# Another accumulator bank for the right half of the last two feed-forward tiles, and the last tile stored in two halves

### What does this kernel compute?

```python
x = x + _L0_xattn_ref(_layernorm(x), ctx, ...)   # channel gates from a top-k mask
x = x + _L0_ffn_ref(_layernorm(x), A, B, Wr, br) # low-rank experts
x = x + _L1_xattn_ref(_layernorm(x), ctx)        # softmax(x ctx^T) ctx
x = x + _L1_ffn_ref(_layernorm(x), W_base, b_base, W_router, A_stack, B_stack)

def _L1_ffn_ref(x, W_base, b_base, W_router, A_stack, B_stack):
...
    probs = jax.nn.softmax(xf @ W_router.T, axis=-1)
    topk_p, topk_i = jax.lax.top_k(probs, 2)
    topk_p = topk_p / jnp.sum(topk_p, axis=-1, keepdims=True)
    combine = jnp.sum(jax.nn.one_hot(topk_i, 8) * topk_p[..., None], axis=1)
    h = jnp.einsum('nd,erd->ner', xf, A_stack) * combine[..., None]
    lora_out = jnp.einsum('ner,eor->no', h, B_stack) * 2.0
    out = xf @ W_base.T + b_base + lora_out
```

### What does the change do?

For tiles 14 and 15 the right half of the base product, with its rise and its addition, uses the bank of L0 (which is also Q0's) in place of F1. The first matmul of that half waits until all attention additions are done (`q_added`, 32) and, for tile 15, until tile 14's right half has been added; it no longer waits for the addition of its own tile's left half. The left half of tile 15 waits for the left addition of tile 14, where it waited for the right one. Tile 15 is stored in two column halves, each after its own addition.

```diff
         F0, L0, L1, F1, Q0, Q1 = (bank[i % 3] for i in range(6))
 
+        LAST_F = NT - 2
+
+        def f1(k):
+            return F1 if k < LAST_F else L0
+
...
+            def store_half(t, half):
+                sp.wait_ge(f_added, 2 * t + half + 1)
+                cols = slice(half * HALF, (half + 1) * HALF)
+                sp.dma_start(out[t][:, cols], resid[:, t, cols]).then_inc(f_stored, 16)
...
                 if there(n - 3):
-                    store(n - 3)
+                    if n - 3 < NT - 1:
+                        store(n - 3)
+                    else:
+                        store_half(n - 3, 0)
+                        store_half(n - 3, 1)
...
-            sp.wait_ge(f_stored, 16 * NT)
+            sp.wait_ge(f_stored, 16 * NT + 16)
...
             def base_right(k, part, *free):
                 since(pe, *free)
-                base(k % 2, F1, right, range(part * DC // 2, (part + 1) * DC // 2))
+                base(k % 2, f1(k), right, range(part * DC // 2, (part + 1) * DC // 2))
 
             def rise_right(k):
-                rise(1, F1, right, f_low_hi, f_low_lo, False).then_inc(f_full, 1)
+                rise(1, f1(k), right, f_low_hi, f_low_lo, False).then_inc(f_full, 1)
...
                 if F:
-                    base_left(k, (f_added, 2 * k))
+                    base_left(k, (f_added, 2 * k if k <= LAST_F else 2 * k - 1))
...
                 if F:
-                    base_right(k, 0, (f_added, 2 * k + 1))
+                    if k < LAST_F:
+                        base_right(k, 0, (f_added, 2 * k + 1))
+                    else:
+                        base_right(k, 0, (q_added, 2 * NT), (f_added, 2 * k if k > LAST_F else 0))
...
             def add_ffn_right(k):
-                add(k, 1, F1, 1.0 / WS, f_full, f_added)
+                add(k, 1, f1(k), 1.0 / WS, f_full, f_added)
```

### What does the profiler show before the change?

How to read it: one execution, slowest core, us unless ns; L and a number is a source line. 1 busy time by engine, 2 the same in 40 slices (tenths; PEclk the granted TensorE clock), 3 DMA queues, 4 the chain that set the end, 5 groups by cost and what they waited for, 6 DMA issues and landing times.

```text
span 645.5 us, 10413 instructions
## 1 busy us (share of the span) xinstructions
PE 499.9 (77%) x3202; PEld 343.0 (53%) x3202; DVE 484.1 (75%) x1546; ACT 415.3 (64%) x1054; POOL 210.6 (33%) x268
## 2 busy tenths in 40 slices
PE   4444746663565333677999999999999999999996
PEld 4444746563565233444565666556566655665542
DVE  2867979996989956887787887787788777656341
ACT  4999989998999876766456654654665454323210
POOL 1203614632635351142422622422433325212220
PEclk9556656657655655698999999999999999999999
DMA  8334373033116589459588587596595694664220
GB/s 298 132 130 88 77 163 130 8 128 131 65 68 173 106 186 215 97 126 207 121 189 165 156 176 168 140 182 178 114 227 135 143 167 103 138 120 99 65 62 36
DMA packets 182483, 87.36 MB, mean 135 GB/s; under 512 B 170753, under 2 KB 170753, under 8 KB 182417
## 3 DMA queue, kind: packets, MB, share of 16 engines
q1 hardware_dynamic: 182272, 86.09, 56.8%
q10 hardware_dynamic: 144, 0.52, 0.3%
HBM read 40.45 MB, written 8.39 MB: 76 GB/s over the span
## 4 chain that ended last, share of the span: by engine, by line
PE 46%; DVE 6%; SPq 6%; DMA 3%; issue 1%; ACT 1%; POOL 0%; ACTq 0%; DVEq 0%; POOLq 0%
PE pair_ps L1044 31%; PE bank L1044 8%; PE l_small L1044 3%; DVE turned_ps L1770 2%; DVE resid L1777 2%; PE q_small L1044 2%; SPq L1229 2%; PE turned_ps L1383 1%; SPq L1106 1%; SPq L1232 1%; SPq L1110 1%; DMA nl_lo<-nl_lr 1%; DMA nl_hi<-nl_hr 1%; DMA nf_lo<-nf_lr 1%; DMA nq_lo<-nq_lr 1%
## 5 line engine op out<-in xcount | busy, mean ns | idle before, releaser
L340 ACT ACTIVATE compared<-keys,lower 128x256 bf16<-128x256 f32 x256 | 126.1, 494 | 10.0 <-DVE lower L743 5.9
L1044 PE MATMUL pair_ps<-base_hi,nf_hi 128*128 128x512 f16 x256 | 97.6, 381 | 2.6 <-DVE resid L1693 2.6
L1044 PE MATMUL pair_ps<-base_lo,nf_hi 128*128 128x512 f16 x256 | 97.4, 380 | 0.0
L1044 PE MATMUL pair_ps<-base_hi,nf_lo 128*128 128x512 f16 x256 | 97.3, 380 | 0.0
L588 PE MATMUL sums_ps<-ones,xn 128*128 128x1 f32 x256 | 55.7, 352 | 33.8 <-DVEq L887 26.3
L588 PEld LDWEIGHTS sums_ps<-ones,xn 128*128 128x128 f32 x256 | 55.2, 332 | 34.6 <-issue 27.1
L1310 POOL TENSOR_TENSOR resid<-resid,bias_bc 128x1024 f32<-128x1024 f32 x16 | 37.7, 2357 | 63.5 <-ACT turned_ps L1097 63.5
L340 ACT ACTIVATION_READ_ACCUMULATOR compared<-keys,lower 128x1 f32 x256 | 47.8, 187 | 0.0
L1567 ACT ACTIVATE gate<-mask,coef,dcoef 128x128 f32<-128x128 uint8 x120 | 47.5, 482 | 0.0
L1081 POOL TENSOR_SCALAR nf_ve<-nf_mv 128x1 f32<-128x1 f32 x16 | 3.7, 229 | 122.7 <-DVE nf_mv L1076 122.6
L1044 PEld LDWEIGHTS pair_ps<-base_hi,nf_hi 128*128 128x128 f16 x256 | 25.2, 98 | 30.6 <-DVE resid L1693 4.1
(11 more groups left out here) (292 smaller groups left out, 1454.3 us busy)
## 6 DMA issues: line engine op xcount, KB each, us to landing
x_in<-in_x_dram SPq DMA_DIRECT2D x16, 512.0 KB, 4.2
x_in<-in_ctx_dram SPq DMA_DIRECT2D x16, 512.0 KB, 4.3
resid<-in_x_dram SPq DMA_DIRECT2D x16, 512.0 KB, 4.3
out_dram<-resid SPq DMA_DIRECT2D x16, 512.0 KB, 3.0
c_in<-in_ctx_dram SPq DMA_DIRECT2D x15, 512.0 KB, 6.5
c_in<-in_L_ffn_W_base_dram SPq DMA_DIRECT2D x4, 512.0 KB, 6.6
keys<-in_L_ffn_W_base_dram SPq DMA_DIRECT2D x4, 512.0 KB, 5.1
c_in<-in_ctx_dram ACTq DMA_DIRECT2D x1, 512.0 KB, 4.6
```

Of the source, the lines that this page charges most:

```text
L340: last = act.activation(compared[b % 2][:, u, :], keys[b % 3][:, u, :], ACT.Sign, bias=lower[b % 3][:, u:u + 1], accum_out=signs[b % 3][:, ...
L1044: last = pe.matmul(acc, w, m, start=(first and n == 0), stop=(final and n == len(pairs) - 1))
```

### How long did it take before?

| what | before |
|---|---|
| median of 3 runs | 645.79 us (644.7 to 647.37) |
| time of the profiled execution | 647.32 us |
| its span | 645.5 us |
| PE busy | 499.9 us (77%) |
| DVE busy | 484.1 us (75%) |
| ACT busy | 415.3 us (64%) |
| mean granted TensorE clock | 0.822 |
| PE in the chain that ended last | 46% |

### What happened to the run time?

Change in run time: -0.56%.

The changed kernel took 641.76 us as the median of five runs (641.22 to 643.38), against 645.79 us before, also over five runs. The ratio is 0.9944 with a 95% interval of 0.9924 to 0.9963: about 4 us, or 0.56%, faster. In twelve later runs it took 643.49 us against 645.75 us for the kernel before, a ratio of 0.9963 (0.9947 to 0.9978). The profiled executions have spans of 645.5 us before and 641.6 us after.

The account below looks back on a forecast made before the run. In the last two tiles the prediction took the chain of waits to run almost wholly through TensorE. Two holes of 1.0 us and 0.8 us from the store sum to 2.8 us: 645.8 - 2.8 = 643.0 us, range 641.5 to 644.8.

Parts of the forecast that it names:

- The wait as the hole: Last two tiles: the right half's first matmul waits for VectorE's 0.70 us addition; removing this gives about 1.0 us per tile.
- The rival put at 646.5 us: Half store lands no earlier than a whole one, holes return as a low-rank product wait; no chance of its own given.
- The bank is free in time: New bank for the right halves: the wait for the last attention product ends near 612.4 us, well before it is needed.
- The store: Last tile's store at the end: left half goes out some 6 us earlier, and halving the bytes saves 0.8 us.
- The prediction's condition: Last store: the 0.8 us saving holds if packets of half the size move at the same rate.
- The sum: Whole kernel: 1.0 + 1.0 + 0.8 = 2.8 us off 645.8 us gives 643.0 us, or 0.43%.
- The likeliest class: Whole time: within 0.5% 0.64, faster by over 0.5% 0.33, slower by over 0.5% 0.03.

### Why was the prediction right, and where one term was off?

**The main cause.** The kernel became faster because in the last two tiles TensorE no longer waits, between the left and the right half of the output columns, for VectorE's 0.70 us addition of the left half: the right half is accumulated in another PSUM bank, which the addition does not read. From the last matmul of the left half to the first of the right it was 1.25 and 1.23 us and is now 0.22 and 0.21 us, so 2.05 us come from there. The smaller last store brings 0.57 us more, from the start of the last addition to the end of the span (3.70 us before, 3.13 us after). Both together are 2.6 us, 0.41%. With the bank change alone the kernel took 643.73 us against 645.94 us, a ratio of 0.9969 (0.9951 to 0.9988), in line with 2.05 us or 0.32%. In the changed kernel with the old wait put back, the matmul waited 0.95 and 0.94 us again, and from tile 14's last three left matmuls to the last addition it took 22.96 us, as against 22.81 us in the kernel before and 20.74 us in the changed one. The time was 645.48 us against 645.94 us (ratio 0.9987, 0.9971 to 1.0002). With the store by halves alone the kernel took 644.73 us against 645.94 us (ratio 0.9982, 0.9964 to 1.0000); that interval is too wide to size 0.57 us, but its trace has 3.08 us in the last stretch, as the three other traces with the halved store have 3.13 to 3.18 us and the three with the whole one 3.70 to 3.78 us.

**The wait as the hole: right.** The prediction read the holes as one wait each, worth about 1.0 us, and both on the path that sets the end. They measured 1.03 and 1.02 us. Nothing took them back later. The rival put at 646.5 us, a new wait at the low-rank product, did not come: TensorE's two waits for the low-rank result total 1.4 us in the last two tiles, before and after, and there is no other wait. The size had to be read from the starts of the matmuls. The idle time that the timeline prints in front of the waiting matmul is 0.86 us, less than what was won. The profile ends a matmul 0.38 us after its start, while in an unbroken row the next one starts 0.22 us after it: 0.86 + 0.38 - 0.22 = 1.02 us. The Trainium skill, Perfetto Trace Analysis, section "Matmuls" under "Optimizing Tensor Performance", asks for independent matmul groups to rotate through different PSUM banks, so that the evacuation of one overlaps the matmuls of the next; the trace agrees, with the addition at 618.67 to 619.36 beside matmuls that run on in the other bank. With the new bank and the old wait together both holes stayed, so here the other bank gives nothing while the wait is left in.

**The bank is free in time: right.** The prediction had the wait for the last attention product end well before the bank is needed. The last attention addition ends at 611.12 us and the first write of the new bank comes at 618.39 us, 7.3 us later. That addition reads another bank; the one that reads the new bank ends at 609.90 us already, so even the wait as written is later than it has to be.

**The store: right in kind, too large in size.** The left half's store went out early, as foreseen: it was issued at 633.43 us, 5.8 us ahead of the right half's at 639.19. For the saving the prediction took 0.8 us, half of the 1.6 us in which it let the bytes of the whole store move. This is the term that was mis-sized, and the mistake is a count: it says eleven slices of 0.15 us, but the view shows nine with bytes in them, 1.35 us, and half of that is 0.68 us. The first and the last slice are moreover only partly filled. The bytes give a better figure: 0.52 MB at the 410 GB/s of a full slice are 1.28 us, and half of that is 0.64 us. Measured, the landing went from 2.6 to 2.0 us, and the stretch from the last addition to the end from 3.70 to 3.13 us, so 0.57 us, with the spans known to 0.1 us. The prediction's condition, that packets of half the size move at the same rate, held roughly: the full slices show 341 to 410 GB/s with a mean of 379, against 382 to 437 with a mean of 410. About 1.3 us of either landing do not depend on the bytes (2.6 - 1.28, and 2.0 - 0.69 for 0.26 MB at 379 GB/s), so that halving once more could give at most another 0.35 us, an estimate from these rows. The Trainium skill, DMA: Bandwidth & Descriptors, section "Anatomy of one DMA — SWDGE (gpsimd) path", splits the time of a DMA issued on GpSimd's path into a fixed part of about 2.0 us and bytes at 436 GB/s. The stores here are issued by SyncE, so only the second part is set beside them: for the 262,144 bytes saved it makes 0.60 us, an estimate by that page, and the measured 0.57 us agrees. The fixed part came out nearer 1.3 us in these stores, and for them the measurement decides.

**The sum: 643.0 us forecast, 641.76 us measured, and why they differ.** The forecast gain was 2.8 us, the traces give 2.6 us for the same stretches, and the first median showed 4.0 us. The rest stands ahead of the last two steps: 1.26 us of the two traces' difference, 1.1 of it arising between 239 and 250 us, where both kernels do the same. Up to the point where tile 14's left half gets its last three matmuls, near 618 us, two traces of the changed kernel differ by 2.34 us (617.73 and 615.39), and the kernel that alters nothing but the last store got there at 616.42 us. The time of the kernel before scatters from 643.61 to 648.53 us in 35 runs. If the change itself shortened that part by 1.3 us, the later twelve runs of the changed kernel should have shown a ratio of 0.9939; they showed 0.9963 (0.9947 to 0.9978), 0.9959 being what the last two steps give. The first five runs alone (0.9924 to 0.9963) allow both. So most of the first median's extra 1.4 us is best read as scatter. A systematic effect of a few tenths of a microsecond ahead of the change is not excluded by these intervals. What the scatter comes from stays open. That 641.76 us lies inside the range, 0.26 us above its lower end, owes something to luck: the forecast gain was right to 0.2 us for the last two steps, while what lies ahead of them moved the first median by another 1.4 us.

**The likeliest class.** The prediction put 0.64 on a change within half a per cent. The first median lies just beyond (0.56%), the later one within (0.37%), and the stretches of the trace say 0.41%. On the side of which bound a median of five runs falls was left to scatter, since the two medians of the changed kernel, 1.7 us apart, lie on either side of it; the prediction's 0.33 for more than half a per cent left room for that.

### What carries over to other kernels?

At the end of a pipeline, steps run out of other work that hid a wait between two accumulations into the same bank: here the wait shows in the last three of the sixteen tiles only (0.86 us idle in the first of them, at 602.78 us), and the change takes it out of the last two. Look there for accumulators that are already idle, move the second accumulation into one, and let it wait for that bank's last reader in place of the old one. Price such a hole by the distance between the starts of the two matmuls, less one ordinary step, and price a store by its bytes over the rate of a full slice, not by the number of slices that are not empty. When a change acts only in the last few microseconds, compare the two traces stretch by stretch from a common event, since the whole times of single runs here scatter by 4.9 us, more than the change gives.

### What did the runs show of the hardware?

- The same program's start varies far more than its end. Up to the last three matmuls of tile 14's left half (about 617 us) two traces of the changed kernel differ by 2.34 us, and the 24 us behind that point by less than 0.1 us. A part of it arises in two transposing DMAs of SyncE's queue near 240 us, which took 6.24 to 7.97 us in seven traces; the cause is open. The mean granted TensorE clock of whole runs (0.82 to 0.86) does not settle it: in 64 runs of the kernel before, the 21 with a clock of 0.84 or more have a median of 646.3 us and the other 43 one of 645.9 us, while in 17 runs of the changed kernel it is 641.7 us for seven and 643.4 us for ten.
- With two waits ahead of a matmul, one of them long fulfilled, 0.14 us passed from the addition's end to the matmul, against 0.05 us with one. This was seen at both places in one trace. In the changed kernel tile 15's matmul also has two waits, both long fulfilled, and starts 0.21 us after the one before it, an ordinary step.
